# Routing tokens in four units into per-expert regions, in groups of 20 and 12 token tiles, on one Trainium2 core

### What does this kernel compute?

```python
h = layernorm(x) * (1 + ca) + sa
x = x + ga * attention(h)                      # 4 batches of 1024 x 1024 scores
h = layernorm(x) * (1 + cb) + sb
probs = softmax(h @ w_router)                  # 8 experts
w, idx = top_k(probs, 2)
y_e = gelu(h @ w1[e] + b1[e]) @ w2[e] + b2[e]  # only for the two chosen e
out = x + gb * sum_k w[k] * y_idx[k]
```

### What does the change do?

- Tokens are routed in four units of 8, 8, 4 and 12 token tiles. The first three make group 0 (20 token tiles, 47 expert tiles), the last is group 1 (12 token tiles, 31 expert tiles); there are 78 expert tiles as before.
- Every expert has a region of fixed size in `slots`, so a unit's rows can be placed before later units are counted. The first row of an expert tile is computed on the chip and read into a register by the DMA queue's engine (`row_i`).
- `slots` is no longer filled with blank rows throughout. Behind each expert's last row GpSimd scatters 128 blank rows, eight scatters for each group; spare tiles at the end of each group are blanked by a DMA.
- Units 0 to 2 are scattered during attention (32 token scatters become 40, and 8 of blank rows); unit 3 during expert tiles 8 to 39, one scatter a tile (24 and 8 of blank rows), with a send at every second tile.
- 24 result buffers `y_sb` instead of 16, laid into memory that attention used.
- Group 0 is combined one token tile for each expert tile from expert tile 55 on (before: two for every three from 54 on); its pairs are asked for at expert tile 51, once 48 results are written (before: 40). Group 1 leaves three chunks for the end instead of four.
- The last two router groups stand later among the first expert tiles.

```diff
-HALVES = 2
-HT = NT // HALVES
-TILES = (HT * P * TOPK + E * (P - 1)) // P
+UNITS = ((0, 8, 0), (8, 8, 0), (16, 4, 0), (20, 12, 1))
+GROUP_TILES = (20, 12)
+UT = 12
+TILES = tuple((n * P * TOPK + E * (P - 1)) // P for n in GROUP_TILES)
+ALL_TILES = sum(TILES)
 ROW = D + 2
 PAIRS = NT * P * TOPK
-NSLOT = HALVES * TILES * P
+REGION = tuple(n * P + P for n in GROUP_TILES)
+SPARE = E - 1
+GROUP_ROWS = tuple(E * r + SPARE * P for r in REGION)
+FIRST_ROW = (0, GROUP_ROWS[0])
+NSLOT = sum(GROUP_ROWS)
 EPS = 1e-5
-THR = HT
+THR = max(GROUP_TILES)
...
-ROUTE0 = GQ * (NG // 2 - 1) + G_STEP[2]
-MOVED = {(ROUTE0 + 1, "b"): ("R", 0, 0)}
-LATE_NORM = ROUTE0 + 2
-TAIL = {NT + 1: (None, ("G", NG - 2, 1)), NT + 2: (("G", NG - 2, 2), None),
-        NT + 3: (None, ("G", NG - 1, 1)), NT + 4: (None, ("G", NG - 1, 2))}
+def group_of(t):
+    return 0 if t < TILES[0] else 1
+COUNTED = {0: 14, 1: 22, 2: 26}
+MOVED = {(i + 1, "b"): ("R", u, 0) for u, i in COUNTED.items()}
+LATE_NORM = COUNTED[0] + 2
+CHOSEN_FIRST = [i + 1 for i in COUNTED.values()] + [NT + 4]
+TAIL = {NT + 2: (("G", NG - 2, 1), None), NT + 3: (("G", NG - 2, 2), ("G", NG - 1, 1)), NT + 4: (("G", NG - 1, 2), None)}
 STEPS = NT + 6
 NBUF = 6
-YBUF = 16
+YBUF = 24
...
-SCATTERS = HT * TOPK
-SCATTER0 = {ROUTE0 + 2 + n: m for n, m in enumerate((3, 3, 4, 4, 5, 5, 4, 4))}
-SCATTER1 = ROUTE1 + 3
-SCATTER1_TILES = TILES - 4 - SCATTER1
+SCATTER0 = {16: (0, 2), 17: (0, 2), 18: (0, 2), 19: (0, 2), 20: (0, 2), 21: (0, 2), 22: (0, 2), 23: (0, 2),
+            24: (1, 4), 25: (1, 4), 26: (1, 4), 27: (1, 4), 28: (2, 4), 29: (2, 4), 30: (2, 4), 31: (2, 4)}
+SCATTER1 = ROUTE1 + 4
+COMBINE0 = TILES[0] + 8
...
     order = [("attend", i) for i in range(NT + 2)]
-    order += [("tile", -2), ("tile", -1), ("attend", NT + 2), ("tile", 0), ("tile", 1), ("attend", NT + 3)]
-    for i in range(NT + 4, STEPS):
-        order += [("tile", i - NT - 2), ("attend", i)]
-    for t in range(ROUTE1, ALL_TILES + 1):
+    order += [("tile", -2), ("tile", -1)]
+    for i in range(NT + 2, STEPS):
+        order += [("attend", i), ("tile", i - NT - 2)]
+    for t in range(STEPS - NT - 2, ALL_TILES + 1):
         order.append(("tile", t))
         if 0 <= t - ROUTE1 < 4:
             order.append(("route", t - ROUTE1))
-        n, rest = divmod((t - TILES - 15) * 2, 3)
-        if rest < 2 and 0 <= n < HT:
+        n = t - COMBINE0
+        if 0 <= n < GROUP_TILES[0]:
             order.append(("weigh", (n, 1)))
-        if rest < 2 and 1 <= n <= HT:
+        if 1 <= n <= GROUP_TILES[0]:
             order.append(("combine", (n - 1, 1)))
-    for a in range(HT, NT, CHUNK):
+    for a in range(GROUP_TILES[0], NT, CHUNK):
...
+        y_sb = pT[:, 0].rearrange("p a b -> p (a b)")[:, 0:YBUF * D].rearrange("p (n d) -> p n d", d=D)
+        wvT = sb("wvT", [P, D])[:]
+        h2T = sb("h2T", [P, GQ * P])[:]
+        sgn_b = h2T.rearrange("p (b d) -> p b d", b=B)
...
-            sp.dma_start(slots_dram.rearrange("(p t) r -> p t r", p=P),
-                         blank[:].rearrange("p (o r) -> p o r", o=1).to_broadcast([P, ALL_TILES, ROW])).then_inc(s("slots_blank"), 16)
+            for g in range(2):
+                spare = FIRST_ROW[g] + E * REGION[g]
+                sp.dma_start(slots_dram[spare:spare + SPARE * P].rearrange("(t p) r -> p t r", p=P),
+                             blank[:].rearrange("p (o r) -> p o r", o=1).to_broadcast([P, SPARE, ROW])).then_inc(s("slots_blank"), 16)
...
             def load_tile(t):
-                if t % TILES == 0:
-                    sp.wait_ge(s(f"scattered_{t // TILES}"), 16 * TOPK * HT)
+                g = group_of(t)
+                if t in (0, TILES[0]):
+                    sp.wait_ge(s("slots_blank"), 32)
+                    sp.wait_ge(s("route_tiles"), g + 1)
+                    sp.wait_ge(s(f"scattered_{g}"), 16 * (TOPK * GROUP_TILES[g] + E))
                 if t >= NBUF:
                     sp.wait_ge(s("xT_mm"), t - NBUF + 1)
                     sp.wait_ge(s("dst_ready"), t - NBUF + 1)
-                sp.dma_start(xs[:, t % NBUF], slots_dram[t * P:(t + 1) * P]).then_inc(s(f"x_in_{t % NBUF}"), 16)
-            def load_pairs(half):
-                end = min(-(-(half + 1) * TILES // YRUN) * YRUN, ALL_TILES)
+                row = sp.value_load(row_i[0:1, t:t + 1], min_val=FIRST_ROW[g], max_val=FIRST_ROW[g] + GROUP_ROWS[g] - P)
+                sp.dma_start(xs[:, t % NBUF], slots_dram[bass.ds(row, P)]).then_inc(s(f"x_in_{t % NBUF}"), 16)
+            def pairs_written(tiles):
...
+                end = min(-(-tiles // YRUN) * YRUN, ALL_TILES)
                 for r in range(YSEM):
                     sp.wait_ge(s(f"y_out_{r}"), 16 * len([t for t in range(end) if t // YRUN % YSEM == r]))
-                for n in range(4):
-                    if half:
-                        sp.wait_ge(s("combined"), CHUNK * (n + 1))
-                    else:
-                        sp.wait_ge(s("output_ready"), NT)
-                    a = half * HT + n * CHUNK
-                    sp.dma_start(yy[:, n], y_pairs[:, a:a + CHUNK]).then_inc(s(f"y_in_{n}"), 16)
+            def load_pairs(c):
+                if c >= 4:
+                    sp.wait_ge(s("combined"), CHUNK * (c - 3))
+                else:
+                    sp.wait_ge(s("output_ready"), NT)
+                sp.dma_start(yy[:, c % 4], y_pairs[:, c * CHUNK:(c + 1) * CHUNK]).then_inc(s(f"y_in_{c % 4}"), 16)
...
-                if what == "tile" and n == TILES + 12:
-                    load_pairs(0)
-                if what == "combine" and n[0] < HT and n[0] % CHUNK == CHUNK - 1:
+                if what == "tile" and n == COMBINE0 - 4:
+                    pairs_written(TILES[0])
+                    for c in range(4):
+                        load_pairs(c)
+                if what == "combine" and n[0] < GROUP_TILES[0] and n[0] % CHUNK == CHUNK - 1:
                     store(n[0] // CHUNK)
-            load_pairs(1)
-            for n in range(NCHUNK // HALVES, NCHUNK):
+                    if n[0] == CHUNK - 1:
+                        load_pairs(4)
+            pairs_written(ALL_TILES)
...
+            done = [0] * len(UNITS)
+            def scatter(u, n):
+                first, tiles, g = UNITS[u]
+                for m in range(done[u], done[u] + n):
                     if m == 0:
-                        pool.wait_ge(s("route_slots"), half + 1)
-                        if half == 0:
-                            pool.wait_ge(s("slots_blank"), 16)
-                    t, k = divmod(m, TOPK)
-                    nc.gpsimd.indirect_dma_start(
-                        out=slots_dram, out_offset=bass.IndirectOffsetOnAxis(ap=slot_i[:, half, k, t:t + 1], axis=0),
-                        in_=h2[:, half * HT + t], in_offset=None).then_inc(s(f"scattered_{half}"), 16)
+                        pool.wait_ge(s("route_slots"), u + 1)
+                    if m < TOPK * tiles:
+                        t, k = divmod(m, TOPK)
+                        rows, slots = h2[:, first + t], slot_i[:, k, first + t:first + t + 1]
+                    else:
+                        e = m - TOPK * tiles
+                        if e == 0:
+                            pool.wait_ge(s("route_blanks"), g + 1)
+                            pool.wait_ge(s("slots_blank"), 32)
+                        rows, slots = blank[:], blank_i[:, g, e:e + 1]
+                    nc.gpsimd.indirect_dma_start(out=slots_dram, out_offset=bass.IndirectOffsetOnAxis(ap=slots, axis=0),
+                                                 in_=rows, in_offset=None).then_inc(s(f"scattered_{g}"), 16)
+                done[u] += n
             def attend(i):
                 if i in SCATTER0:
-                    scatter(0, sum(n for j, n in SCATTER0.items() if j < i), SCATTER0[i])
+                    scatter(*SCATTER0[i])
...
-                    if SCATTER1 <= n < SCATTER1 + SCATTER1_TILES:
-                        a, z = ((n - SCATTER1 + m) * SCATTERS // SCATTER1_TILES for m in (0, 1))
-                        scatter(1, a, z - a)
-                        now = sent + (1 if (n - SCATTER1) % 5 in (0, 2, 4) else 0)
+                    if SCATTER1 <= n < SCATTER1 + TOPK * GROUP_TILES[1] + E:
+                        scatter(3, 1)
+                        now = sent + (n - SCATTER1) % 2
                     else:
                         now = min(sent + 2, n)
...
+            def route(u, stage):
+                first, n, g = UNITS[u]
+                totals, upto = (t[:, 0:E * n].rearrange("p (e t) -> p e t", e=E) for t in (totals_all, upto_all))
+                here = first_e[:, g] if u in (0, 3) else next_e[:, u - 1]
...
+                if stage == 2:
+                    nc.vector.tensor_scalar(blank_i[:, g], next_e[:, u], lane[:], None, ALU.add).then_inc(s("route_blanks"), 1)
+                    link(nc.vector.tensor_tensor(count[:], next_e[:, u], first_e[:, g], ALU.subtract))
```

(154 more changed lines are left out.)

22 lines of the change are left out of this document (6 added, 16 removed).

### What does the profiler show before the change?

How to read it: one execution, slowest core, us unless ns; L and a number is a source line. 1 busy time by engine, 2 the same in 40 slices (tenths; PEclk the granted TensorE clock), 3 DMA queues, 4 the chain that set the end, 5 groups by cost and what they waited for, 6 DMA issues and landing times.

```text
span 400.1 us, 8745 instructions
## 1 busy us (share of the span) xinstructions
PE 334.8 (84%) x2549; PEld 313.1 (78%) x2549; DVE 289.2 (72%) x1154; ACT 202.3 (51%) x507; POOL 180.4 (45%) x196
## 2 busy tenths in 40 slices
PE   2898999999999988989497899998399999999000
PEld 1667999999899987878487799998299999998000
DVE  4788888887988797586588866675156678887190
ACT  2456554665456434443065456655046677777130
POOL 4022013320333017777313677777777755445140
PEclk9999999999999999989689999999589999999755
DMA  6499999500000001111211233321323743232640
GB/s 171 132 273 133 134 124 178 131 2 2 1 2 0 2 2 48 47 55 52 63 33 43 73 94 83 97 81 55 99 81 88 255 115 80 59 102 67 193 136 26
DMA packets 46445, 34.11 MB, mean 85 GB/s; under 512 B 9056, under 2 KB 41824, under 8 KB 46400
## 3 DMA queue, kind: packets, MB, share of 16 engines
q1 hardware_dynamic: 41328, 24.17, 30.5%
q0 software_dynamic: 4544, 9.38, 7.1%
q10 hardware_dynamic: 528, 0.00, 0.1%
HBM read 16.88 MB, written 16.66 MB: 84 GB/s over the span
## 4 chain that ended last, share of the span: by engine, by line
PE 43%; POOL 20%; DVE 16%; issue 10%; DMA 4%; ACT 3%; DVEq 2%; POOLq 0%; ACTq 0%; SPq 0%
POOL slots L469 15%; PE ps_o L1040 8%; PE ps_s L1112 8%; PE ps_t L1127 7%; PE ps_t L1054 4%; POOL pairs L491 4%; PE ps_s L966 3%; PE ps_s L968 3%; PE ps_s L967 3%; ACT probs L594 1%; DVE pT L920 1%; PE ps_m L1026 1%; DVE nmax L829 1%; DMA x_sb<-in_L_attn_x_dram 1%; DVEq L330 1%
## 5 line engine op out<-in xcount | busy, mean ns | idle before, releaser
L594 ACT ACTIVATE probs<-ps_s,b_t 128x128 f32<-128x128 f32 x312 | 89.0, 370 | 63.2 <-PE ps_s L1112 51.9
L491 POOL DMA_INDIRECT pairs<-y_sb,dst_i x78 | 75.9, 973 | 57.0 <-DVE y_sb L906 45.1
L1127 PE MATMUL ps_t<-w_sb,probs 128*128 x624 | 84.3, 279 | 4.2 <-ACT probs L594 2.9
L1112 PE MATMUL ps_s<-xT,w_t 128*128 128x128 f32 x624 | 86.2, 283 | 1.9 <-DVE b_t L896 1.2
L1112 PEld LDWEIGHTS ps_s<-xT,w_t 128*128 128x128 f32 x624 | 79.0, 199 | 3.1 <-issue 2.9
L1127 PEld LDWEIGHTS ps_t<-w_sb,probs 128*128 128x128 f32 x624 | 76.7, 194 | 5.5 <-issue 5.4
L469 POOL DMA_INDIRECT slots<-h,slot_i x64 | 62.9, 982 | 25.6 <-issue 18.8
L1040 PE MATMUL ps_o<-v_sb,pT 128*128 128x128 f32 x512 | 63.1, 277 | 2.1 <-DVE o_gated L737 2.1
L1040 PEld LDWEIGHTS ps_o<-v_sb,pT 128*128 128x128 f32 x512 | 60.9, 192 | 5.1 <-DVE o_gated L737 3.8
L565 ACT ACTIVATE probs<-ps_s,nmax 128x1024 f32<-128x1024 f32 x32 | 35.6, 1112 | 41.2 <-DVE nmax L829 41.1
L436 POOL TENSOR_TENSOR rstd<-var,mhalf 128x4 f32<-128x4 f32 x16 | 16.3, 1020 | 84.9 <-DVE var L641 64.2
(11 more groups left out here) (163 smaller groups left out, 448.2 us busy)
## 6 DMA issues: line engine op xcount, KB each, us to landing
slots<-blank SPq DMA_DIRECT2D x1, 5070.0 KB, 50.9
xs<-slots SPq DMA_DIRECT2D x78, 65.0 KB
pT<-pairs SPq DMA_DIRECT2D x8, 512.0 KB, 6.2
x_sb<-in_L_attn_x_dram SPq DMA_DIRECT2D x4, 512.0 KB, 4.1
w_sb<-in_L_ffn_w_dram SPq DMA_DIRECT2D x1, 2048.0 KB, 51.6
out_dram<-x_sb SPq DMA_DIRECT2D x8, 256.0 KB, 2.4
pairs<-y_sb,dst_i POOLq DMA_INDIRECT x78
slots<-h,slot_i POOLq DMA_INDIRECT x64, 2.3
```

Of the source, the lines that this page charges most:

```text
L491: nc.gpsimd.indirect_dma_start(out=y_dram, out_offset=bass.IndirectOffsetOnAxis(ap=dst_i[:, u, 0:1], axis=0), in_=y_sb[:, u], in_offset=No ...
L594: ins = nc.scalar.activation(gT[:, t % 2, j * P:(j + 1) * P], ps_h(t)[:, j * P:(j + 1) * P], ACT.Gelu_apprx_tanh, bias=b1_t[:, t % 3, j:j ...
L1112: ins = nc.tensor.matmul(ps_h(t)[:, j * P:(j + 1) * P], w1_t[:, t % 3, j * P:(j + 1) * P], xT[:, t % 3], start=True, stop=True)
L1127: ins = nc.tensor.matmul(ps_y(t - 1), gT[:, (t - 1) % 2, j * P:(j + 1) * P], w[:, bass.ds(at + j * D, D)], start=(j == 0), stop=(j == HB - 1))
```

### How long did it take before?

| what | before |
|---|---|
| time, median of 3 (lowest to highest) | 401.22 us (400.02 to 401.73) |
| span of the profiled execution | 400.1 us |
| TensorE (PE) matmul busy | 334.8 us, 84% |
| VectorE (DVE) busy | 289.2 us, 72% |
| ScalarE (ACT) busy | 202.3 us, 51% |
| GpSimd (POOL) busy | 180.4 us, 45% |
| chain that ended last, by engine | PE 43%, POOL 20%, DVE 16%, issue 10%, DMA 4% |
| POOL's scatters of tokens into `slots` | 64, 982 ns each, 15% of the chain |
| POOL's sends of results into `pairs` | 78, 973 ns each, 4% of the chain |

### Did it help?

New time over old: 1.050, so slower.

The change made the kernel slower: 421.46 us median (418.56 to 422.44) against 401.22 us, a ratio of 1.050 with a 95% interval of 1.0465 to 1.0535. The profiled execution took 422.19 us, with a span of 420.3 us.

A forecast was written before the change was run, and what follows sets the result against it. GpSimd was taken to bound the handover between the two sets of expert tiles; 13.1 us removed (handover 11, end 2.1) less 11 us for a new stall gives about 2 us gained: 399.1 us, range 390 to 406 us.

The forecast's parts named there:

- the handover: Between the two sets of expert tiles, 275 to 300 us: 11 us back, 8 us idle and 3 us lower clock.
- the end: After the last send: three chunks of combining instead of four, one being 2.1 us of VectorE, removed.
- the new stall: Tile loads behind group 0's pairs, about 313 to 321 us: about 8 us stall plus some 3 us at lower clock.
- the strongest way to the other side: At the new stall: next tiles' loads wait for all four pair chunks, 2 MB; stall about 15 us, time about 405 us.
- GpSimd's pace: Expert stage: 32 scatters and 16 sends from about 222 to about 282 us; 48th send starts at about 313 us.
- hides behind TensorE: Attention and expert tiles: routing in three units and combining at every expert tile hide behind TensorE, so no cost.

The follow-up runs named there:

- the four edits together: Changed kernel with combining three tiles later, group 1's blank rows by DMA, first unit's scatters a step later, second norm's rows in old place: 397.15 us, ratio 0.9902.
- the six experiments: Edits to the changed kernel: combining later 413.01 us; blank-row DMA 409.23; pair loads spread 413.67; scatters later 417.11, plus norm rows back 417.36; the four edits together 397.15.

### Why was the prediction wrong: a stall that it named came out larger, and three costs that it put at nothing?

The forecast was 399.1 us (390 to 406); the kernel took 421.46 us against 401.22 us. Stretches below run between the starts of VectorE's instructions: the row maximum of an attention step, or the copy of an expert tile.

**Main cause: the tile loads stopped behind a wait for GpSimd's sends.** In the kernel after the change the engine that issues tile loads waits 16.9 us for 48 results to be written, so that it can ask for the pairs to combine, because GpSimd still has the same 32 scatters and 78 sends to issue in the expert stage, one every 1.26 us. Its first scatter there starts at 234.9 us (223.2 us before), the 48th send at 326.1 us (315.8 us before); the kernel before asked for the pairs after 40 sends, the 40th of which started at 305.6 us. TensorE, no longer held up where the second set of expert tiles begins, runs out of tiles at 322.8 us and waits 14.7 us for tile 57, and the stretch from tile 56 to 60 takes 26.1 us in place of 8.8 us: 17.3 us, the largest loss in a kernel that grew by 20.2 us. With eight of GpSimd's scatters taken over by a DMA the wait was 5.5 us and the time 409.2 us; with the combining three tiles later, 10.1 us and 413.0 us; with the four pair loads spread between tile loads, 8.6 us and 413.7 us. With the first two of these together and two smaller edits in attention the wait came to 2.5 us, the stretch took 8.4 us and the kernel 397.2 us, 1% under the kernel before. The Trainium skill ("DMA: Bandwidth & Descriptors", Anatomy of one DMA) says that DMA engines do not wait on semaphores and that the wait is made by the issuing sequencer before dispatch. The trace agrees: from 311.5 to 328.5 us that engine issued no load at all, though only the loads of pairs needed the results.

**Right: the handover.** The prediction expected 11 us back where the second set of expert tiles begins. Tile 35 to 56 fell from 50.7 to 39.8 us: 10.9 us.

**Right in kind: the end.** One chunk of combining less was put at 2.1 us; from the last send to the end it took 25.4 us in place of 29.2 us, 3.8 us less.

**Mis-sized: the new stall.** It was forecast, at tile 55 to 57 and for this reason, as 8 us of waiting and 3 us of lower clock. The wait was 14.7 us, for two reasons. First, the forecast counted the load of one chunk after the send, 8 us from the 48th send's start to the end of the stall; it was 11.4 us, because the next tile's load was issued behind four chunks, 2 MB in all, 3.1 us after the send had landed, and took 6.0 us itself (2.1 us is the median of the tile loads). The prediction had named just this as the strongest way to the other side, at about 15 us and 405 us; it was the likelier case, since the loads stand in that order in the program. Second, TensorE was to run out as the 48th send starts, both at 313 us; it ran out 3.3 us ahead of it. GpSimd's pace was forecast rightly (32 scatters and 16 sends took 60.8 us, about 60 forecast), its start was not: 234.9 us in place of about 222 us. The first scatter now stands behind the send of tile 6, so later attention and slower first tiles delay it. Together with the lower clock the stall cost 17.3 us, not 11.

**Wrong: "hides behind TensorE".** The prediction took routing in three units inside attention, and combining at every expert tile, to cost nothing; it had no term for the two router groups that the change moves among the first expert tiles. Three stretches grew:

- Row maximum 15 to 18, in which the first unit is routed: 15.5 to 24.0 us. Windows of 5 us, before and then after (stretch, length, busy time of PE, PE's weight loads, VectorE, ScalarE and GpSimd, granted clock, DMA share, GB/s):

```profile
100.00:105.00 5.00, 4.74 (x37) 4.13 (x35) 4.86 (x26) 2.04 (x3) 1.51 (x3) 1.00 0.00 0
105.00:110.00 5.00, 4.42 (x34) 4.21 (x35) 4.86 (x22) 2.91 (x5) 1.99 (x2) 1.00 0.01 2
110.00:115.00 5.00, 5.00 (x42) 4.82 (x41) 4.68 (x16) 1.32 (x4) 1.02 (x1) 1.00 0.00 0
```

```profile
100.00:105.00 5.00, 3.03 (x17) 2.56 (x16) 4.35 (x17) 0.98 (x1) 2.00 (x2) 0.84 0.01 3
105.00:110.00 5.00, 5.00 (x32) 4.75 (x32) 3.23 (x15) 1.25 (x3) 1.15 (x1) 0.82 0.00 0
110.00:115.00 5.00, 2.40 (x18) 2.24 (x17) 4.97 (x8) 1.21 (x2) 4.44 (x5) 0.86 0.09 28
```

  TensorE idles for 2 us while VectorE counts the unit (the values' matmuls wait 1.97 us for it), runs at a lower clock after that, and idles again for 2.6 us for GpSimd's modulation. With the first scatters a step later and the second norm's rows back in their place the stretch took 19.8 us; against the 22.5 to 24.0 us of the kernels without these edits, 2.7 to 4.2 us of the loss are order. The other 4.3 us, the count itself ahead of a row maximum and the clock after it, are read from the trace and were not undone. Row maximum 18 to 31, with the second and third units in it, takes 70.7 us as before, when it held the routing of the first half. VectorE and TensorE were both nearly full in steps 15 to 18 before (4.86 and 4.74 of 5 us), so there was little to hide behind; the prediction looked at TensorE alone.

- Tile 0 to 13: 32.3 to 36.4 us. The last router groups now stand between more expert tiles, and ScalarE changes tables oftener. Table loads from 195 to 245 us, before and then after (instruction, busy us, mean ns, idle before):

```profile
L594 ACT ACT_TABLE_LOAD x2 | 2.6, 1283 | 0.6 <-PE ps_s L1112 0.5
L584 ACT ACT_TABLE_LOAD x1 | 1.3, 1283 | 0.0
```

```profile
L644 ACT ACT_TABLE_LOAD x3 | 3.8, 1283 | 1.4 <-PE ps_s L1173 1.4
L634 ACT ACT_TABLE_LOAD x2 | 2.6, 1283 | 0.0
```

  Two more loads of 1.28 us are 2.6 us. The granted clock is a rival: from 200 to 220 us it is 0.73 after and 0.91 before. No run tells how the 4 us divide between them. In exchange TensorE no longer waits 4.8 us for the second norm ahead of tile 0, and the stretch before it is 2.0 us shorter, though TensorE now waits 3.2 us for the first two tile loads, which are held until the last of GpSimd's scatters of blank rows has landed.

- Tile 60 to 77: 34.2 to 41.8 us, and still 39.1 us with the four edits together, where no long wait is left. There the chain that ended last runs through VectorE's instructions from tile to tile, about 2.3 us a tile, and TensorE is busy for 18.1 us from 340 to 360 us, 19.8 us before. So about 5 us are put down to combining one token tile at each expert tile in place of two at every three; no run took that back. The rest is a second, shorter wait: the load of a fifth pair chunk and a store stand ahead of tile 65's load, and TensorE waited 3.1 us for it in the change's profile; in those of the six experiments a wait of 1.5 to 3.0 us stands there or three tiles later.

So the gains came to 17.2 us (10.9, 3.8, 2.0 and 0.5 at the start; 13.1 were forecast), and the losses to 37.5 us (17.3, 8.6, 4.0 and 7.6; 11 were forecast).

### What carries over to other kernels?

When an engine's work is moved behind other work of the same engine, nothing is freed: count its instructions, from when the first can start, up to the last one that somebody waits for, and find whose queue holds that wait. A wait on results in the queue that also loads the next tiles stops all loads, so ask for results only when they are sure to be there, keep bulk loads from standing ahead of the next tile's, or use up less of the slow engine. Where two engines are both nearly full (here 4.86 and 4.74 of 5 us), added work has little to hide behind, and a gap that it makes may cost again at the lower clock.

### What did the runs show of the hardware that was not expected?

- A 65 KB tile load issued behind four 512 KB loads in one queue took 6.0 to 6.9 us to land in the change and five experiments, against a median of 2.1 us; behind one such load it took 3.3 us. In the change the core's DMA engines are fully busy meanwhile (share 1.01 to 1.03, 335 to 340 GB/s from 330 to 338 us).
- In the change TensorE idled for 1.97 us in attention, until 102.8 us; from 104 to 106 us its granted clock was 0.50, the lower level (1.2 GHz), and sixteen matmuls that take 1.95 to 2.03 us at the upper level (2.4 GHz) took 3.24 us. It did not always follow: with the blank rows by DMA the same gap of 1.96 us was followed by a granted clock of 1.00 and sixteen matmuls in 1.95 us, and only the next gap, of 2.58 us, by 0.50. The gap of 14.7 us was followed by 0.50 from 338 to 342 us, with tile matmuls of 1.71 us for eight, against 0.9 to 1.1 us.
- A change of ScalarE's table showed as 1.28 us, and the next activation, where it did not wait for VectorE, started 0.01 to 0.02 us after it. The Trainium skill ("ScalarE: Activation LUTs", What ACT_TABLE_LOAD costs) gives about 1.28 us for the load and about 1.38 us more for draining; the load agrees, and no such drain shows here.
